# Layer norm statistics in groups of four tiles, and shared experts of eight tiles in the routing stage, in a two-layer decoder kernel

## The diff under test

The statistics are taken for four tiles, then VectorE normalizes tiles and takes the statistics of a later one after each (in the memory phase: three after each of the first four steps). The first 512 rows of x are loaded first. Loops of these phases are unrolled. In the routing phase tiles 8 to 15 come first and tiles 0 to 7 stay transposed on chip; after the logits TensorE computes the shared experts of those eight tiles in chunks of up to 128 units by 512 rows, the rank matmuls stand behind the third chunk, GpSimd does the elementwise work of the first four chunks ahead of its scatters and VectorE that of the rest behind its chain; x plus the shared result goes to DRAM. The shared phase computes the other eight tiles, and finishes one of the early ones in each step by gathering and adding. The ternary blocks go, one a step, into the shared phase of layer 0. The paired attention's first loads of v are issued ahead of its loop. The diff, cut:

```diff
+def tile_stats(dve, n, t, x, x_loaded, stats, mean_var, ln_step):
+
+    dve.wait_ge(x_loaded[t // NTB], 16)
+    if n >= 2:
+        dve.wait_ge(ln_step, 2 * n - 2)
+    dve.bn_stats(stats[n % 2][:, :], x[:, t, :]).then_inc(ln_step, 1)
+    dve.wait_ge(ln_step, 2 * n + 1)
+    dve.bn_aggr(mean_var[:, t, :], stats[n % 2][:, :]).then_inc(ln_step, 1)
...
         def _(sp):
+            load_x(sp, x, x_in, x_loaded, (0,))
+            sp.dma_start(ident[:, :], ident_dram).then_inc(ident_in, 16)
             sp.dma_start(w_raw[:, :, :], w_qkvT).then_inc(w_in, 16)
-            load_x(sp, x, x_in, x_loaded)
-            sp.dma_start(ident[:, :], ident_dram).then_inc(consts_in, 16)
+            load_x(sp, x, x_in, x_loaded, (1,))
             sp.dma_start(cos[:, :, :], cos_dram).then_inc(consts_in, 16)
             sp.dma_start(sin[:, :, :, :], sin_dram).then_inc(consts_in, 16)
             if rms:
                 sp.dma_start(head_gain[:, :], gain).then_inc(consts_in, 16)
+            load_x(sp, x, x_in, x_loaded, (2, 3))
 
             def step(st):
...
-            layer_norm_stats(dve, x, x_loaded, stats, mean_var, var_eps, std, rstd, ln_step, var_ready, std_ready)
-            dve.wait_ge(consts_in, 16 * NCONST)
-            if not rms:
-                dve.wait_ge(w_hi_ready, 1)
-                dve.tensor_tensor(w_lo[:, :, :], w_raw[:, :, :], w_hi[:, :, :], ALU.subtract).then_inc(w_lo_ready, 1)
+            for t in range(NTB):
+                tile_stats(dve, t, t, x, x_loaded, stats, mean_var, ln_step)
+            tiles_var(dve, NTB, slice(0, NTB), mean_var, var_eps, ln_step, var_ready)
...
+                if st.first(1) and not rms:
+                    dve.wait_ge(w_hi_ready, 1)
+                    dve.tensor_tensor(w_lo[:, :, :], w_raw[:, :, :], w_hi[:, :, :], ALU.subtract).then_inc(w_lo_ready, 1)
+                if st.first(3):
+                    dve.wait_ge(consts_in, 16 * NCONST)
...
+                    if t % NTB == 0:
+                        tiles_rstd(dve, t // NTB, slice(t, t + NTB), std, rstd, std_ready, rstd_ready)
                     if st.reused(0):
                         dve.wait_ge(x_ps_ready, t - 1)
                     dve.tensor_scalar(xn[q][:, :], x[:, bass.ds(t, 1), :].rearrange("p o d -> p (o d)"), mean_var[:, bass.ds(t, 1), 0],
                                       rstd[:, bass.ds(t, 1)], ALU.subtract, ALU.mult).then_inc(xn_ready, 1)
-            pipeline(dve, NT, 5, step)
+                    if t + NTB < NT:
+                        tile_stats(dve, t + NTB, t + NTB, x, x_loaded, stats, mean_var, ln_step)
+                        if t % NTB == NTB - 1:
+                            tiles_var(dve, t + NTB + 1, slice(t + 1, t + NTB + 1), mean_var, var_eps, ln_step, var_ready)
+            unrolled(dve, NT, 5, step)
...
+                if st.base < NTB:
+                    for t in range(NTB + 3 * st.base, NTB + 3 * st.base + 3):
+                        tile_stats(dve, t, t, x, x_loaded, stats, mean_var, ln_step)
+                if st.base == NTB - 1:
+                    tiles_var(dve, NT, REST, mean_var, var_eps, ln_step, var_ready)
+            unrolled(dve, NT, 4, step)
...
+    GE = EARLY // NTB
+    CHUNKS = [(k, c * P, min(P, U - c * P)) for k in range(2) for c in range(m.chunks)]
+    NCH = len(CHUNKS)
+    NALL = GE * NCH
+    ON_POOL = 4
+    RANKS_AFTER = 2
+    DOWN_AFTER = {min(NCH * (g + 1) + 1, NALL - 1): g for g in range(GE)}
+
+    def tile_of(n):
+        return (n + EARLY) % NT
+
+    def group_of(n):
+        return slice(tile_of(n), tile_of(n) + NTB)
...
+        def hT_hi(i):
+            return x_room[:, i % 8, :]
+
+        def hT_lo(i):
+            return x_room[:, 8 + i % 8, :]
...
+        def multiply(e, i):
+            n, p = rows_of(i), i % 2
+            e.wait_ge(up_ready, i + 1)
+            if i >= 2:
+                e.wait_ge(h_lo_ready, i - 1)
+            e.tensor_tensor(h[p][0:n, :], silu[p][0:n, :], up[p][0:n, :], ALU.mult).then_inc(h_ready, 1)
+
+        def low_part(e, i):
+            n = rows_of(i)
+            e.wait_ge(h_hi_ready, i + 1)
+            if i == ON_POOL:
...
+            for i in range(ON_POOL):
+                if i > 0:
+                    low_part(pool, i - 1)
+                multiply(pool, i)
+            low_part(pool, ON_POOL - 1)
...
+            def high_part(i):
+                n = rows_of(i)
+                act.wait_ge(h_ready, i + 1)
+                if i >= 8:
+                    act.wait_ge(down_ready, NTB * ((i - 8) // NCH + 1))
+                act.activation(hT_hi(i)[0:n, :], h[i % 2][0:n, :], ACT.Copy).then_inc(h_hi_ready, 1)
+
+            for i in range(NALL):
+                n, p = rows_of(i), i % 2
+                act.wait_ge(gate_ready, i + 1)
+                if i >= 2:
+                    act.wait_ge(h_ready, i - 1)
+                act.activation(silu[p][0:n, :], gate_ps[0:n, :], ACT.Silu).then_inc(silu_ready, 1)
+                if i > 0:
+                    high_part(i - 1)
+                act.wait_ge(up_ps_ready, i + 1)
+                act.activation(up[p][0:n, :], up_ps[0:n, :], ACT.Copy).then_inc(up_ready, 1)
...
+            for n in range(NT):
+                pe.wait_ge(xn_ready, n + 1)
+                if n >= 2:
+                    pe.wait_ge(xT_ready, n - 1)
+                for c in range(KD):
+                    mm = pe.transpose(x_ps[n % 2][:, c * P:(c + 1) * P], xn[n % 2][:, c * P:(c + 1) * P], ident[:, :])
+                mm.then_inc(x_ps_ready, 1)
+                if n == NTB + 1:
+                    pe.wait_ge(r_ready, 2)
+                if n >= NTB and n % NTB == 1:
+                    router(n // NTB - 1)
+            router(TG - 1)
...
+            def shared_up(i):
+                g = i // NCH
+                k, c0, n = CHUNKS[i % NCH]
+                cols = slice(g * S, (g + 1) * S)
+                if i < NCH:
+                    pe.wait_ge(w_split, 2 * (3 * k + 2))
+                for part, (out_ps, freed, done) in enumerate(((gate_ps, silu_ready, gate_ready), (up_ps, up_ready, up_ps_ready))):
+                    if i > 0:
+                        pe.wait_ge(freed, i)
+                    units = slice(part * U + c0, part * U + c0 + n)
+                    todo = [(w[:, k, c, units], u[:, c, cols]) for c in range(KD)
+                            for w, u in three_passes(shared.up_hi, shared.up_lo, xT_hi, xT_lo)]
+                    for q, (w, u) in enumerate(todo):
+                        mm = pe.matmul(out_ps[0:n, :], w, u, start=q == 0, stop=q == len(todo) - 1)
+                    mm.then_inc(done, 1)
...
+            for i in range(NALL):
+                shared_up(i)
+                if i == RANKS_AFTER:
+                    pe.wait_ge(ones_set, 1)
+                    pe.wait_ge(chosen_ready, 1)
+                    pe.matmul(pre_ps, before[:, :], chosen[:, :, :], start=True, stop=True)
+                    pe.matmul(tot_ps, all_ones[:, :], chosen[:, :, :], start=True, stop=True).then_inc(ranks_ready, 1)
+                if i in DOWN_AFTER:
+                    g = DOWN_AFTER[i]
+                    for t in range(NTB * g, NTB * (g + 1)):
+                        shared_down(t)
...
+            def early_out(t):
+                p = t % 2
+                dve.wait_ge(down_ready, t + 1)
+                dve.wait_ge(x_again_in[p], 16 * (t // 2 + 1))
+                if t >= 2:
+                    dve.wait_ge(early_stored[p], 16 * (t // 2))
+                dve.tensor_tensor(out[p][:, :], y_ps[t % 4][:, :], x_again[p][:, :], ALU.add).then_inc(out_ready, 1)
+
+            for i in range(ON_POOL, NALL):
+                if i > ON_POOL:
+                    low_part(dve, i - 1)
+                multiply(dve, i)
+                if i == NALL - 1:
+                    low_part(dve, i)
+                if i in DOWN_AFTER:
+                    g = DOWN_AFTER[i]
+                    for t in range(NTB * g, NTB * (g + 1)):
+                        early_out(t)
...
+            for t in range(LATE):
+                if t >= 2:
+                    pool.wait_ge(early_ready, t - 1)
+                for k in range(2):
+                    pool.indirect_dma_start(early_y[t % 2][:, k, :], None, y_dram, bass.IndirectOffsetOnAxis(ap=slots[:, t, k:k + 1], axis=0)).then_inc(early_gathered[t % 2], 16)
...
-            pipeline(pe, NT, DEPTH, step, 4)
+                if job:
+                    if st.live(1):
+                        pe.wait_ge(xT_lo_ready, st.item(1) + 1)
+                    job.tensor(pe, st.base)
+            unrolled(pe, LATE, DEPTH, step, 4)
...
+            def finish_early(t):
+                p = t % 2
+                dve.wait_ge(early_loaded[p], 16 * (t // 2 + 1))
+                dve.wait_ge(early_gathered[p], 32 * (t // 2 + 1))
+                if t > 0:
+                    dve.wait_ge(early_ready, t)
```

(105 more changed lines are left out.)

391 lines of the change are left out of this document (229 added, 162 removed).

## What the kernel has to compute

```python
x = x + _L0_attn_ref(_layernorm(x, axis=-1), ...)
x = x + _L0_xattn_ref(_layernorm(x, axis=-1), ctx_2048, ctx_2048, L0_xattn_gamma)
x = x + _L0_ffn_ref(_layernorm(x, axis=-1), ...)      # 8 experts and the shared ones, units of 352
x = x + _L1_attn_ref(_layernorm(x, axis=-1), ...)     # its weights are made ternary first
x = x + _L1_xattn_ref(_layernorm(x, axis=-1), ctx_2048, mask_BxS2_bk0)
x = x + _L1_ffn_ref(_layernorm(x, axis=-1), ...)      # 16 experts and the shared ones, units of 256
# _L0_ffn_ref, on h = rows of the layer norm
wmat = (one_hot(topk_i, N_EXPERTS) * topk_w[..., None]).sum(axis=1)
e = jnp.einsum('ntf,nhf->nth', jax.nn.silu(g) * u, down_w)
routed = jnp.einsum('nth,tn->th', e, wmat)
shared = jax.nn.silu(h @ sh_gate_w.T) * (h @ sh_up_w.T) @ sh_down_w.T
return routed + shared
# ternary_linear of _L1_attn_ref
scale = jnp.clip(jnp.mean(jnp.abs(wg), axis=-1, keepdims=True), 1e-08, None)
q = jnp.clip(jnp.round(wg / scale), -1.0, 1.0)
```

## Baseline

| what | value |
|---|---|
| time, median of 3 runs | 2935.07 us (2931.35 to 2936.4) |
| the profiled execution's own time | 2944.5 us |
| its span in the trace | 2943.0 us |
| granted clock of TensorE over the span | 0.865 |
| busy: PE, PEld, DVE, ACT, POOL | 77%, 55%, 60%, 42%, 40% |

### Profiler output for the unedited kernel

The page is one execution under the profiler, slowest core; times in us unless marked ns, Lnnn a source line. Parts: engine busy times, 40 slices in busy tenths (PEclk is TensorE's granted clock), DMA queues, the critical chain, the costliest instruction groups (busy, mean ns, idle before and its releaser), DMA issues. The chain is left out here.

```text
span 2943.0 us, 43587 instructions
## 1 busy us (share of the span) xinstructions
PE 2256.0 (77%) x12528; PEld 1610.9 (55%) x12528; DVE 1760.7 (60%) x3183; ACT 1224.7 (42%) x1720; POOL 1176.6 (40%) x1136
## 2 busy tenths in 40 slices
PE   5669999966999231899989946699767840999899
PEld 4523333334666120788879945355455620888798
DVE  5457888626566456788833358566237461777544
ACT  2226776633333112778821123255322210888521
POOL 1244333332344423799921102122235025788611
PEclk9858999778999555899999978699888955999999
DMA  4542221137676524444333223444254231565433
GB/s 153 174 175 84 66 64 61 42 119 240 163 181 163 164 52 79 169 132 132 98 109 107 78 105 98 109 110 111 85 178 148 79 119 39 185 200 192 152 126 104
DMA packets 259875, 363.77 MB, mean 124 GB/s; under 512 B 61368, under 2 KB 142552, under 8 KB 255912
## 3 DMA queue, kind: packets, MB, share of 16 engines
q1 hardware_dynamic: 181928, 258.84, 28.1%
q0 software_dynamic: 35584, 82.46, 9.4%
q10 hardware_dynamic: 42240, 20.98, 2.4%
HBM read 365.03 MB, written 113.98 MB: 163 GB/s over the span
## 5 line engine op out<-in xcount | busy, mean ns | idle before, releaser
L1028 DVE TENSOR_REDUCE attn_neg_max<-attn_s_ps 128x1 f32<-128x512 f32 x512 | 323.5, 684 | 113.0 <-PE attn_s_ps L972 112.6
L935 ACT ACTIVATE attn_probs<-attn_st_ps 128x1024 f32<-128x1024 f32 x256 | 254.5, 1024 | 170.3 <-PE attn_st_ps L953 169.5
L972 PE MATMUL attn_s_ps<-attn_k_st,attn_q_st 48*128 48x512 f32 x512 | 220.5, 515 | 54.3 <-DMA attn_k_st<-kT_parts 34.5
L972 PEld LDWEIGHTS attn_s_ps<-attn_k_st,attn_q_st 48*128 48x128 f32 x512 | 99.0, 214 | 234.1 <-DVE attn_neg_max L1028 169.5
L2778 DVE TENSOR_TENSOR ffn0experts_up_lo<-ffn0experts_up_raw,ffn0experts_up_hi 128x1408 fp32r<-128x1408 f32 x80 | 189.8, 2372 | 41.0 <-ACT ffn0experts_up_hi L2674 41.0
L2667 POOL TENSOR_TENSOR ffn0experts_dn_lo<-ffn0experts_dn_raw,ffn0experts_dn_hi 128x1536 fp32r<-128x1536 f32 x40 | 186.8, 4671 | 19.1 <-ACT ffn0experts_dn_hi L2707 17.2
L2778 DVE TENSOR_TENSOR ffn1experts_up_lo<-ffn1experts_up_raw,ffn1experts_up_hi 128x1024 fp32r<-128x1024 f32 x96 | 141.7, 1477 | 87.7 <-ACT ffn1experts_up_hi L2674 87.7
L953 PE MATMUL attn_st_ps<-attn_q_st,attn_k_st 50*128 50x512 f32 x512 | 173.6, 493 | 2.8 <-DMA attn_q_st<-attn_max_lo 2.0
L1515 DVE CUSTOM_DVE_ANT_0 attn_masked<-attn_s_ps,attn_mask 128x512 f32<-128x512 f32 (+3 forms) x256 | 120.9, 490 | 80.4 <-PE attn_s_ps L1453 78.3
L406 POOL TENSOR_TENSOR qkv_q_cos<-qkv_qkv,qkv_cos 128x640 f32<-128x640 f32 x32 | 51.1, 1597 | 267.5 <-ACT qkv_qkv L353 259.9
L991 PE MATMUL attn_o_ps<-attn_probs,attn_v 128*32 128x512 f32 x1024 | 155.6, 684 | 0.3
(11 more groups left out here) (516 smaller groups left out, 7022.0 us busy)
## 6 DMA issues: line engine op xcount, KB each, us to landing
ffn0experts_up_raw<-in_w_up SPq DMA_DIRECT2D x40, 1408.0 KB
ffn1experts_up_raw<-in_w_up SPq DMA_DIRECT2D x48, 1024.0 KB
ffn0experts_dn_raw<-in_w_down SPq DMA_DIRECT2D x40, 768.0 KB
ffn1experts_dn_raw<-in_w_down SPq DMA_DIRECT2D x48, 512.0 KB
qT_parts<-qkv_qT_hi ACTq DMA_DIRECT2D x48, 256.0 KB
attn_q_st<-qT_parts SPq DMA_DIRECT2D x128, 96.0 KB
attn_q_st<-qT_parts SPq DMA_DIRECT2D x48, 256.0 KB, 3.6
ffn_y<-ffn1experts_y SPq DMA_DIRECT2D x48, 256.0 KB, 3.4
```

Of the source, the lines that this page charges most:

```text
L935: act.activation(probs[g][:, :, :], st_ps[g % 2][:, :, :], ACT.Exp, scale=scale).then_inc(exp_ready, 1)
L972: pe.matmul(s1_ps[BANK[g]][:, :], q_st[p][half, hp, qt * P:(qt + 1) * P], k_st[p][half, :], start=True, stop=True).then_inc(s1_ready, 1)
L1028: dve.tensor_reduce(neg_max[p % 2][:, col:col + 1], s1_ps[BANK[g]][:, :], AX.X, ALU.max, negate=True).then_inc(s1_read, 1)
```

## A guess before measuring

TensorE was taken to bound the shared-expert phases and to idle in routing. Shared phases -84 and -74, routing -8 and -6, projections and memory -28 sum to -200 us on 2935; forecast 2738 us, range 2700 to 2785.

## Measured

| what | before | after |
|---|---|---|
| time, median of 4 runs | 2933.21 us (2929.76 to 2936.4) | 2744.84 us (2738.57 to 2755.86) |
| the profiled execution's own time | 2944.5 us | 2739.86 us |
| its span in the trace | 2943.0 us | 2738.3 us |
| granted clock of TensorE over the span | 0.865 | 0.904 |
| busy: PE, PEld, DVE, ACT, POOL | 77%, 55%, 60%, 42%, 40% | 81%, 57%, 64%, 45%, 44% |

What follows compares the result with a forecast made beforehand.

Steps and rivals of the forecast that it cites:

- The main cause: Shared-expert phases, bound by TensorE: eight tiles leave each, about -99 and -74 us; -84 and -74 us after the 15 us charge.
- the forecast phases: Shared experts -84 and -74 us, routing -8 and -6, two projection stages -10 each, memory stage -8.
- The step that failed: Routing stages: moved tiles fit into TensorE's idle 131 and 111 us, and the stages shrink by 8 and 6 us.
- Two terms: Routing stages: layer norm starts some 12 us earlier; rank matmuls and scatter stand behind moved work, about 10 us.
- the moved tiles' 95 us: Layer 0's routing stage: the moved tiles need about 95 us, which fits into TensorE's idle 131 us.
- The memory phase, forecast -8: Memory stage: twelve of 16 statistics run behind the first tile and x is loaded first, about -8 us.
- The projections, forecast -10 each: Two projection stages: twelve of 16 statistics run behind the first tile, x loaded first, about -10 us each.
- The 15 us charged to layer 0's shared phase: Layer 0's shared phase, with the ternary job moved in: 15 us for added transposes, the start and the tail.
- The prediction's strongest way to a slower kernel: Routing stages: moved tiles kept behind the scatter at 0.54 clock, stages end 137 and 114 us later, 3000 us; slower 0.02.

## Review

### Why the prediction was right in its total and wrong in the routing stages

The forecast was 2738 us; its sum, -200 us on 2935, gives 2735. Measured were 2744.84, a difference of -188.4 from 2933.21. The main cause was forecast rightly. The total is closer than the steps were, and that is in part luck: in the pair of traces the forecast phases give -177.1 us, 23 short of the -200, with the routing stages 20 us of it, and the other 11 us of the medians lie in no phase that was forecast.

**The main cause, as forecast.** The two shared-expert phases were bound by TensorE, with a result every 12.4 and 9.0 us: from the first result to the last in layer 0 it was busy for 184.68 of 187.3 us. Eight of sixteen tiles left each. The phases fell by 84.0 and 75.0 us, against forecasts of -84 and -74. The work they lost now runs in the routing stages, where TensorE was idle for three quarters of the time: it takes 106.9 us in layer 0 and 72.5 us in layer 1. With the moved tiles' work left out the routing stages took 139.0 and 138.2 us instead of 179.4 and 149.9, so 106.9 + 72.5 us of moved work cost 40.4 + 11.7 us. With the routing and shared phases changed and all others put back as before, the kernel took 2780.4 us, a ratio of 0.9479, where the whole change has 0.9362.

Layer 0's 40.4 us are paid for by what left its routing stage, which without the moved tiles is 38.9 us shorter than before (139.0 against 177.9). That isn't the ternary job alone. Layer 1, which has no such job, is 7.3 us shorter without the moved tiles (138.2 against 145.5), as its layer norm starts earlier and its router groups run between the tiles; so an estimate for the ternary job is 38.9 - 7.3 = 31.6 us. It costs at most 15.5 us where it stands now. By these figures the -153.1 us of the four phases are about -122 from the moved tiles, -16 from the ternary job and -15 from the rest of the routing stages' change. The ternary job was not moved alone, so the split is an estimate.

**The step that failed: the routing stages would shrink by 8 and 6 us.** They took 1.5 and 4.4 us more in this pair of traces; by the means over the traces with and without the changed mixture (not counting the trace without the moved tiles) -0.4 and +5.0. Two terms had been priced, layer norm 12 us earlier and the scatters 10 us later through the moved work. They give -2, not -8 and -6: the rest had no term behind it, and nothing had been charged for work that ends behind the scatters.

Layer norm started early, but its loop ended no earlier. In layer 0 the first normalized tile came 12.6 us into the stage instead of 25.6, the last 57.3 instead of 57.9. Windows of VectorE's layer norm loop, before and after, show why (start and end, length, then busy time and count of PE, PEld, DVE, ACT and POOL):

```profile
1018.50:1053.90 35.40, 17.70 (x64) 11.44 (x64) 23.74 (x33) 10.29 (x17) 15.32 (x8) 0.50 0.47 161
```

```profile
970.00:1017.00 47.00, 24.10 (x100) 13.24 (x100) 40.91 (x62) 9.25 (x19) 25.78 (x14) 0.67 0.54 192
```

The statistics that had stood ahead of the loop stand in it, and a loop in which VectorE was busy for 23.74 of 35.4 us became one in which it is busy for 40.91 of 47.0. The gain came from the router groups that run between the tiles: the experts were chosen 77.0 us into the stage instead of 86.3. The moved work took it back. The waits of the kernel after in 1010 to 1136 us (total, times, longest, in us):

```profile
DVE ffn0route_base L2701 <- PE ffn0route_rank_ps L2603: 7.9, 1, 7.9
```

VectorE waits 7.9 us for rank matmuls that stand behind three chunks of shared work in TensorE's order, and GpSimd reaches its scatters 96.4 us into the stage where it had been 95.9. Last ahead of them is its own product for the fourth chunk, which ended 2.0 us behind the slots that VectorE's chain gives. With the moved work out the scatters begin 85.6 us in. So both priced terms were right in size, 10.3 us gained and 10.8 us lost (10.3 and 9.9 in layer 1), and at the scatters they cancel.

What came behind the scatters differs by layer. In layer 0 TensorE ends the stage, and the moved tiles' 95 us were 106.9: 432 matmuls, 0.23 us each in the middle (185 in 42.5 us), 0.27 in the last stretch (129 in 34.5). Those 11.9 us are more than the miss of 9.5. In layer 1 scatters and moved matmuls end within 2 us of each other. The scatters began 93.4 us into it (93.8 before) and were issued in 41.6 us, 1.0 more than before. The last 14.9 us, 3.8 more than before, hold this line of the timeline of the kernel after, the last result of the moved tiles:

```profile
2352.19 0.69 DVE L2743 TENSOR_TENSOR ffn1route_out<-ffn1route_log_ps,ffn1route_x_again 128x512 f32<-128x512 f32 x1 [3.74 <-DMA ffn1route_x_again<-x]
```

Its matmuls had ended at 2348.1; it waited 3.74 us for rows of x that are loaded a second time, to be added; each such load is issued only when the result two tiles before it is done. With the moved tiles' work left out, these loads and the stores behind them remain, and the end was still 13.1 us, 2.0 more than before; so part of the 3.8 us comes with the loads and stores and not with the matmuls. That the wait is what lengthened the end was read from the trace and not tried.

**The memory phase, forecast -8, gave -2.9** (-3.8 by the means over the traces). The first transpose came 12.6 us into the phase instead of 33.9. Then program order took it back. Timeline of VectorE in the kernel after, first normalized tile and the statistics behind it:

```profile
2070.20 0.75 DVE L2201 TENSOR_SCALAR memory_xn<-memory_x,memory_mean_var,memory_rstd 128x512 f32<-128x512 f32 x1
...
2080.09 0.69 DVE L132 BATCH_NORM_STATS2 memory_stats<-memory_x 128x6 f32<-128x512 f32 x1 [9.13 <-DMA memory_x<-x]
```

The statistics that follow the first tile are of rows that had not come in. VectorE stood 9.13 us before them, with normalized tiles to make behind it, and TensorE's next transposes waited 11.6 us.

**The projections, forecast -10 each, gave -10.1 and -11.0** (-14.4 and -9.1 by the means over the traces; with the old code the first one took 146.2 to 152.5 us). With routing and shared phases put back as before, these three phases and the loads of v were what was left, and the kernel took 2907.6 us against 2943.29 on that chip, a ratio of 0.9879.

**The 15 us charged to layer 0's shared phase** were 220.2 - 8 x 12.44 = 120.7 us against 136.2, or 15.5: the first result comes 36.6 us into the phase instead of 29.4 (7.2), seven steps are 0.63 us longer (4.4), and the end after the last result is 8.1 us instead of 4.2 (3.9). The charge was right in size. That VectorE's work for the ternary blocks is most of it would be the easy reading, since its load in that phase is 93.33 us of 136.2. With that arithmetic replaced by one copy the phase was still 131.0 us.

**What the pair of traces would have taught wrongly.** The largest difference outside the mixture, -27.5 us in layer 0's paired attention, looks like the early loads of v. It isn't: those loads alone made a ratio of 0.9988 (0.9964 to 1.0011), and the full change without them took 2748.42 us. In the trace of the kernel before TensorE was granted 0.84 over 150 us of that stage, and 1.00 in a trace in which the attention's code was the same; that stage took 451 to 460 us in all seven other traces. Without it the pair gives 204.7 - 27.5 = 177.2 us, and the means over the traces of the seven changed phases add up to -179.3. The 188.4 us of the medians is 9 us more. The interval of the ratio spans 176 to 198 us, so the figures don't contradict each other; where the 9 us lie these traces can't say, as executions of the kernel before alone ran from 2920.0 to 2954.9 us over all chips.

The prediction's strongest way to a slower kernel, moved tiles behind the scatters at a clock of 0.54, did not come. Their matmuls ran under the scatters, at 1.00 in layer 0 and 0.96 in layer 1.

### What to carry to other kernels

Work of the bounding engine that is moved into a stage where that engine idles costs only what it adds to the stage's own chain and what sticks out behind it: 40.4 of 106.9 us and 11.7 of 72.5 us here. Price it by leaving it out of the new stage, and put nothing of the chain (here the rank matmuls and GpSimd's scatters) behind it in program order. Statistics spread between tiles bring the first tile forward, but not the last one when the engine that takes them fills the loop, and not when the next statistics are of rows still on their way. A second load of rows that are only to be added can stand ahead of the last result, so it is worth issuing early (not tried here). Before a difference between two traces is given to a change, look at the granted clock of that stage in both.

### What the runs showed of the hardware

**The clock fell behind short waits for keys.** Windows of the kernel before, in the paired attention, ahead of a fall and after it:

```profile
510.00:520.00 10.00, 9.19 (x53) 3.66 (x53) 8.68 (x16) 7.18 (x8) 3.14 (x6) 1.00 0.20 63
520.00:530.00 10.00, 9.08 (x54) 3.27 (x57) 8.69 (x16) 7.24 (x9) 3.12 (x7) 1.00 0.18 54
530.00:534.70 4.70, 3.90 (x28) 1.33 (x20) 4.28 (x8) 3.19 (x4) 1.67 (x4) 1.00 0.23 73
534.70:572.20 37.50, 36.28 (x138) 13.63 (x142) 22.30 (x39) 17.89 (x20) 11.30 (x22) 0.53 0.14 44
```

and TensorE's first matmul of the last window:

```profile
534.72 0.49 PE L972 MATMUL attn_s_ps<-attn_k_st,attn_q_st 48*128 48x512 f32 x1 [0.73 <-DMA attn_k_st<-kT_parts]
```

TensorE had been busy for about nine tenths at 1.00 (2.4 GHz), waited 0.73 us for the DMA that brings keys, and then ran 37.5 us at 0.53, close to the level of 1.2 GHz, while busy for 36.28 us of them. From 225 us on, as long as the matmuls of this stage last, the eight traces (of both kernels and of the six experiments) show five falls from 1.00, and each stands right behind a wait for this DMA: 0.65 and 0.73 us in the kernel before (at 446.1 and 534.7 us), 0.73 us without the ternary arithmetic, 0.87 us with the early loads of v alone, 1.32 us in the kernel after. The waits of 0.53 to 0.55 us for VectorE that come about every 12 us in all eight traces were followed by none. The Trainium skill, "TensorE: Matmul & The Clock Gate", section "HAM oscillation — how this bites in real kernels", tells of a clock that falls when matmuls wait on a DMA. The traces agree, but such a wait isn't enough: with routing and shared phases put back as before, TensorE waited 1.36 us for another load (`attn_max_lo`) and stayed at 1.00. Why the keys came late in one execution and not in another, and why this fall lasted 37.5 us and the other four about 10 us or less, no run shows.

In the routing stages the granted clock went from 0.54 to 0.85 and 0.82 as TensorE was filled, from 44.68 busy us of 176 to 132.27 of 179.4 in layer 0.

**GpSimd and VectorE shut each other out.** One operation of VectorE with two inputs in SBUF, in the kernel before, in that without the moved work, and in the kernel after:

```profile
L2495 DVE TENSOR_TENSOR ffn1route_prob<-ffn1route_prob,ffn1route_chosen x1: 421/421/421, 2426.4 to 2426.4; 128x256 f32<-128x256 f32 x1
```

```profile
L2628 DVE TENSOR_TENSOR ffn1route_prob<-ffn1route_prob,ffn1route_chosen x1: 420/420/420, 2258.5 to 2258.5; 128x256 f32<-128x256 f32 x1
```

```profile
L2694 DVE TENSOR_TENSOR ffn1route_prob<-ffn1route_prob,ffn1route_chosen x1: 1461/1461/1461, 2285.6 to 2285.6; 128x256 f32<-128x256 f32 x1
```

What ran on GpSimd beside it in the kernel after:

```profile
2285.52 1.29 POOL L2441 TENSOR_TENSOR ffn1route_x<-ffn1route_h,ffn1route_x 128x512 fp32r<-128x512 f32 x1 [2.04 <-ACT ffn1route_x L2519]
```

GpSimd's product began 0.12 us ahead of VectorE's, which took 1.46 us instead of 0.42. A second one, beside GpSimd's next product, took 1.51. The Trainium skill, "SBUF — State Buffer", section "SBUF: two separate sides", says that a VectorE operation with two SBUF inputs and a GpSimd operation that reads SBUF take a shared pair of ports in turn, each for the whole of its instruction; the trace agrees. It holds the other way round too. This product of GpSimd began 0.05 us behind such a VectorE operation and took 1.51 us instead of 1.29:

```profile
2303.26 1.51 POOL L2441 TENSOR_TENSOR ffn1route_x<-ffn1route_h,ffn1route_x 128x512 fp32r<-128x512 f32 x1 [2.04 <-ACT ffn1route_x L2519]
```

The first two VectorE operations were 2.1 us longer, (1.46 - 0.42) + (1.51 - 0.42), and that cost nothing: VectorE then waited 4.34 us for the rank matmuls. What counts is the chain behind that wait. There two such operations in layer 0 took 1.12 and 1.27 us instead of 0.22 and 0.29, and two in layer 1 0.96 and 1.15 us instead of 0.42 each, so the slots came 1.9 and 1.3 us later. Here even that was hidden, as GpSimd's last product ended 2.0 and 1.5 us behind the slots. In a kernel whose scatters wait for VectorE alone it would count (an inference from these times, not tried).
